# A two-layer gated cross-attention kernel: an earlier reciprocal and an earlier bank release in layer one, a rearranged VectorE chain at the end

## The chip, the cores and the metric

One Trainium2 chip, one of its cores. The metric is the device time of one execution in microseconds; a kernel's time is the median of several executions.

## What is computed

The input `x` has 4 batches of 256 tokens with 512 features; the context has 64 rows per batch. Four steps follow each other, each added to `x` after a tanh gate, each on a layer norm of `x`:

1. Layer 0 attention: 32 query heads and 8 key/value heads of 128 features. Keys and values come from the 64 context rows and the 256 tokens of the batch (320 keys). Queries and keys are RMS-normalised per head; softmax; output projection.
2. A mixture step: the softmax over 64 experts, its top 8 weights, and a weighted mix of expert rows.
3. Layer 1 attention: the same with the 64 context rows alone as keys.
4. A linear layer 512 to 512 on inputs and weights rounded to a 4-bit float grid with a power-of-two scale for each block of 32 ("MXFP4"), plus a bias.

```python
x = x + tanh(g_xattn[0]) * L0_xattn(layernorm(x), ctx)
x = x + tanh(g_ffn[0])   * L0_ffn(layernorm(x))
x = x + tanh(g_xattn[1]) * L1_xattn(layernorm(x), ctx, mask)
x = x + tanh(g_ffn[1])   * L1_ffn(layernorm(x))     # out = q4(x) @ q4(w).T + bias
```

## The kernel before, in words

Each engine has one instruction stream that is written out by hand; engines meet by counting semaphores (`wait(engine, semaphore, value)`, `.then_inc`). Exact float32 products are made of three fp32r matmuls (`three`, lines 303 to 307: low times high, high times low, high times high), so a tensor exists as a high and a low part. The high part is a cast on ScalarE, the low part a subtraction on VectorE.

An attention layer has 8 groups (one key/value head and four query heads each) of 8 slots. Slot `s` of group `g` is unit `u = 8g + s`: one batch (`s // 2`) and one pair of heads (`s % 2`). `run_slots` walks over groups and slots; a software pipeline runs in each slot: scores of unit `u`, transposes and value products of unit `v = u-1`, the output product of tile `t = u-3`, the query projection of step `k = u+4`, and key/value projections of batch `n` of the next group (tiles 0 and 1 in even slots, the context tile 2 in slots 3 and 7, `context_slot`). The last units, for which `k` or `n` no longer exist, have shorter slots.

Layer 0, one slot of `attn_pe` on TensorE: scores 0 and 1, transposes of the normalised probabilities (`transposes(v, s, [0, 1])`, line 569, which waits for `pn_ready` of GpSimd), the query projection into `q_bank` (`project_q`, by way of lines 305 to 307), key transposes, the third transposes (line 573), scores 2 and 3, the output product into `d_bank`, the value products into `o_bank`, the sums for the query norm (line 370), the key/value projections into `q_bank` and `d_bank`. Ahead of the query projection TensorE waits for `kv_free`, which counts the key/value tiles that VectorE is through with; in an even slot it wants all three tiles of the batch before. The third of them ends with line 951 (`vc_lo`), which reads SBUF alone.

Layer 0, one slot of `attn_dve` on VectorE: the row maxima of scores 0 and 1 (`biases([0, 1])`, lines 831 and 835), the low parts of the transposes (854), the low part of the queries (889), the first reciprocal (`inverse_sum(0)`, line 844), low parts of keys, third transposes (859), `biases([2, 3])`, the query sums (`query_parts`, lines 338 and 341), the output's accumulation into `xs` (915; in the last 8 tiles also batch-norm statistics, 919), the second reciprocal (`inverse_sum(1)`, line 844 again), the low part of the attention output (929), query variance (386), and for key/value tiles the raw key copy (941) and the low parts (943, or 950 and 951 for the context tile). Each reciprocal lets GpSimd scale two heads' probabilities (lines 509 and 511); ScalarE makes the exponentials with their row sums (729, with an accumulator read each).

Layer 1 (`attn1_*`): scores of a unit are four groups of two 128-column matmuls (1112), in which the key's high part fills columns 0 to 63 and its low part columns 64 to 127; ScalarE copies the second half out (1258), VectorE adds it (1349), scales (1353), takes the maximum (1358); ScalarE takes exponentials (1295), VectorE sums (1389) and inverts (1392), GpSimd scales (1047), TensorE transposes (1172), ScalarE and VectorE split (1302, 1397). Beside this, `vw` (context values times output weights) is split by lines 1284 and 1378.

The end: tiles 0 to 7 go in four pairs through `pair_stats`, `pair_units` (1644 to 1657), `pair_steps` (1664 to 1667), and the rounding by an added and subtracted constant and the scale: `pair_rounded_pool` (1672 to 1676) on GpSimd for pairs 0 and 1, `pair_rounded` (1681 to 1684) on VectorE for pairs 2 and 3. TensorE transposes a tile (1733), ScalarE copies it (1740), TensorE makes the product (1747) and adds the bias (1748), VectorE adds the result to `xs` (1711), and SyncE writes the tile to HBM.

Of the kernel before, what the change touches and what calls it, by code (L numbers as in the profile page):

```python
# [32 lines left out]
def build(nc, x, ctx_in, mask, g_xattn, g_ffn, wq, wo, wkv, qn, kn, rw, rb, eb, fw, fb, out):  # L33
    with ExitStack() as ctx:
# [154 lines left out]
        class Layer:  # L189
            def __init__(self, l):  # L190
# [35 lines left out]
                self.kv_free = s("kv_free")  # L226
                self.k_step = s("k_step")
# [20 lines left out]
        def context_slot(s):  # L248

            return s in (3, 7)  # L250

# [43 lines left out]
        def output_bank(t):  # L295

            return s_bank[0] if isinstance(t, int) and t == UNITS - 1 else d_bank

# [242 lines left out]
        def attn_pe(pe, L):  # L541
# [80 lines left out]
            def slot(g, s):  # L622
# [22 lines left out]
                if exists(k, UNITS):  # L645
# [4 lines left out]
                    if not filling(g):  # L650
                        wait(pe, L.kv_free, n * 3 + (0 if even else 1), NB * 3)
# [165 lines left out]
        def attn_dve(dve, L):  # L817
            def slot(g, s):
# [86 lines left out]
                last = at(g, s, LAST, 7)  # L905
                if last:
                    inverse_sum(1)
                    moe_normalize(dve)
# [13 lines left out]
                if not last:  # L922
                    inverse_sum(1)
# [94 lines left out]
        def attn1_pool(pool, L):  # L1018
            def slot(g, s):
# [47 lines left out]
                if at(g, s, GROUPS, 2):  # L1067
                    pair_rounded_pool(pool, 1)
                    pair_rstd(pool, 3)
            run_slots(pool, slot)  # L1070

        def attn1_pe(pe, L):
            misc = o_bank[1]

            def slot(g, s):
# [26 lines left out]
                if exists(u, UNITS):  # L1102
# [122 lines left out]
        def attn1_act(act, L):  # L1225
            misc = o_bank[1]

            def slot(g, s):
# [25 lines left out]
                if exists(u, UNITS):  # L1254
# [63 lines left out]
        def attn1_dve(dve, L):  # L1318
            misc = o_bank[1]

            def slot(g, s):
# [22 lines left out]
                if exists(u, UNITS):  # L1344
                    dve.wait_ge(L.s_low, u + 1)
# [3 lines left out]
                    dve.tensor_tensor(raw[:, :, 0, :], raw[:, :, 0, :], x4, ALU.add).then_inc(L.dve_step, 1)  # L1349
                    dve.wait_ge(L.dve_step, u * 3 + 1)  # L1350
# [6 lines left out]
                    dve.wait_ge(L.dve_step, u * 3 + 2)  # L1357
# [238 lines left out]
        BESIDE_POOL = range(1, POOL_PAIRS + 1)  # L1596
# [72 lines left out]
        def pair_rounded_pool(pool, p):  # L1669
            v, a = qv[:, p, :, :], qa[:, p % 2, :, :]  # L1670
# [5 lines left out]
            pool.tensor_tensor(blocks(xqb[:, p % 2, :, :]), blocks(v), wide(1, p), ALU.mult).then_inc(fq_pool, 1)  # L1676

        def pair_rounded(dve, p):
            v, a = qv[:, p, :, :], qa[:, p % 2, :, :]
# [446 lines left out]
```

## Time and profile before

| | |
|---|---|
| median of three runs | 1403.86 us (1401.22 to 1405.86) |
| the profiled execution, its own time | 1408.42 us |
| its span, first to last instruction | 1406.6 us |
| TensorE busy | 1323.4 us, 94% |
| VectorE busy | 1050.8 us, 75% |
| ScalarE busy | 820.9 us, 58% |
| GpSimd busy | 828.5 us, 59% |
| mean granted TensorE clock | 0.975 of full |

Layer 0 takes the stretch to about 870 us, layer 1 that to about 1372 us; the linear layer's rounding and products end the run. A busy share is an average over stages; a wait in a view is the time that an engine sat idle before an instruction, with the engine and line that ended it.

### The profile page before, as it was taken

To read this page: it belongs to the slowest core of one execution; us is meant where nothing else is said; L and a number is where in the kernel's file an instruction comes from. 1 tells how busy PE (TensorE), PEld (TensorE's weight loads), DVE (VectorE), ACT (ScalarE), POOL (GpSimd) and SP (SyncE) were. 2 spreads that over 40 slices of the span, in tenths; PEclk is the share of its full clock that TensorE was granted. 3 is DMA by queue.
4 is the path that set the end of the run, shared out by engine and by line. 5 is a ranking of instruction groups with operands and counts; after the bars stand their busy time and mean duration, and the time that the engine had idled before them with its cause. 6 is when DMAs were issued, how large, how long until landed. Compare 5 with 4: busy or idle time off the path is not lost.

```text
span 1406.6 us, 25980 instructions
## 1 busy us (share of the span) xinstructions
PE 1323.4 (94%) x7400; PEld 1125.6 (80%) x7400; DVE 1050.8 (75%) x2627; ACT 820.9 (58%) x2186; POOL 828.5 (59%) x1028
## 2 busy tenths in 40 slices
PE   6899999999999999999999989899999999999965
PEld 5778888888888888888888777677888888888852
DVE  7676777777767777777677766679777877777898
ACT  3455555555555555555555553476677777777741
POOL 6475474574564664664754454357767667667543
PEclk9999999999999999999999998799999999999976
DMA  4010010010010110110110010111111112111001
GB/s 129 9 61 16 1 61 16 22 38 15 28 39 7 37 30 7 37 30 7 38 37 15 24 44 11 38 45 44 55 45 52 46 36 67 45 35 55 8 1 60
DMA packets 27878, 49.01 MB, mean 35 GB/s; under 512 B 4145, under 2 KB 4401, under 8 KB 27826
## 3 DMA queue, kind: packets, MB, share of 16 engines
q1 hardware_dynamic: 27826, 48.38, 10.9%
q8 instruction: 25, 0.41, 0.1%
q14 instruction: 27, 0.22, 0.1%
HBM read 46.27 MB, written 2.10 MB: 34 GB/s over the span
## 4 chain that ended last, share of the span: by engine, by line
PE 68%; DVE 17%; issue 6%; ACT 5%; POOL 4%; DMA 0%; DVEq 0%; SPq 0%; ACTq 0%; POOLq 0%
PE q_bank L305 9%; PE q_bank L307 8%; PE q_bank L306 8%; PE d_bank L305 5%; PE d_bank L307 5%; PE d_bank L306 5%; PE o_bank L305 3%; PE s_bank L1112 3%; PE o_bank L307 3%; PE o_bank L306 3%; PE t_bank L569 3%; DVE nmx L831 2%; PE s_bank L305 2%; PE s_bank L306 2%; PE s_bank L307 2%
## 5 line engine op out<-in xcount | busy, mean ns | idle before, releaser
L509 POOL TENSOR_TENSOR probs<-probs,rs 128x512 f32<-128x512 f32 x128 | 133.6, 1044 | 297.6 <-DVE rs L844 297.6
L729 ACT ACTIVATE probs<-s_bank,nb,rq 128x320 f32<-128x320 f32 x256 | 156.6, 617 | 171.9 <-DVE nb L835 171.9
L305 PE MATMUL q_bank<-xT_lo,wq_hi 128*128 128x512 f32 x480 | 194.9, 406 | 7.1 <-DVE vc_lo L951 5.3
L307 PE MATMUL q_bank<-xT_hi,wq_hi 128*128 128x512 f32 x480 | 188.4, 393 | 0.0
L306 PE MATMUL q_bank<-xT_hi,wq_lo 128*128 128x512 f32 x480 | 187.6, 391 | 0.0
L321 POOL TENSOR_TENSOR rq<-rq_var,mhalf 128x8 f32<-128x8 f32 x64 | 106.0, 1657 | 91.9 <-DVE rq_var L389 76.3
L889 DVE TENSOR_TENSOR qT_lo<-q_bank,qT_hi 128x512 fp32r<-128x512 f32 x60 | 41.5, 692 | 120.9 <-ACT sq L356 120.9
L305 PEld LDWEIGHTS q_bank<-xT_lo,wq_hi 128*128 128x128 f32 x480 | 90.5, 189 | 31.7 <-DVE vc_lo L951 8.0
L831 DVE TENSOR_REDUCE nmx<-s_bank 128x1 f32<-128x320 f32 x256 | 113.1, 483 | 2.5
L307 PEld LDWEIGHTS q_bank<-xT_hi,wq_hi 128*128 128x128 f32 x480 | 90.4, 188 | 20.5
L306 PEld LDWEIGHTS q_bank<-xT_hi,wq_lo 128*128 128x128 f32 x480 | 90.8, 189 | 17.5
L305 PE MATMUL d_bank<-wo_lo,oT_hi 128*128 128x512 f32 x252 | 100.5, 399 | 1.5 <-POOL wo_lo L471 1.3
L307 PE MATMUL d_bank<-wo_hi,oT_hi 128*128 128x512 f32 x252 | 99.1, 393 | 0.0
L306 PE MATMUL d_bank<-wo_hi,oT_lo 128*128 128x512 f32 x252 | 99.0, 393 | 0.0
L741 ACT CAST pT_hi<-t_bank 128x512 fp32r<-128x512 f32 x128 | 68.9, 591 | 48.5 <-PE t_bank L569 48.5
L1378 DVE TENSOR_TENSOR vw_lo<-o_bank,vw_hi 64x512 fp32r<-64x512 f32 x128 | 87.6, 685 | 4.9 <-ACT vw_hi L1284 3.3
L305 PE MATMUL s_bank<-kT_lo,qT_hi 128*128 128x320 f32 x256 | 86.4, 338 | 0.5 <-DVE qT_lo L889 0.5
L854 DVE TENSOR_TENSOR pT_lo<-t_bank,pT_hi 128x512 fp32r<-128x512 f32 x128 | 82.1, 682 | 0.8 <-ACT pT_hi L741 0.8
L1284 ACT CAST vw_hi<-o_bank 64x512 fp32r<-64x512 f32 x128 | 74.5, 582 | 10.5 <-PE o_bank L307 9.6
L1384 DVE TENSOR_TENSOR qT_lo<-q_bank,qT_hi 128x512 fp32r<-128x512 f32 x60 | 41.5, 692 | 52.2 <-ACT sq L361 51.9
L1289 ACT CAST qT_hi<-q_bank 128x512 fp32r<-128x512 f32 x60 | 35.2, 586 | 76.8 <-PE q_bank L307 76.8
L306 PE MATMUL s_bank<-kT_hi,qT_lo 128*128 128x320 f32 x256 | 78.9, 308 | 0.0
(372 smaller groups left out, 4301.2 us busy)
## 6 DMA issues: line engine op xcount, KB each, us to landing
raw_a<-in_wq SPq DMA_DIRECT2D x64, 256.0 KB, 2.6
raw_a<-in_wkv SPq DMA_DIRECT2D x32, 256.0 KB, 2.7
raw_o<-in_wo SPq DMA_DIRECT2D x32, 256.0 KB, 2.7
raw_o<-in_wo SPq DMA_DIRECT2D x8, 512.0 KB, 3.8
raw_a<-in_wo SPq DMA_DIRECT2D x8, 512.0 KB, 3.4
xs<-in_x SPq DMA_DIRECT2D x8, 256.0 KB, 4.9
out<-xs SPq DMA_DIRECT2D x8, 256.0 KB, 2.1
fwv<-in_fw SPq DMA_DIRECT2D x4, 256.0 KB, 2.6
```

What stands on the lines that cost most here:

```text
L305: pe.matmul(dst, lhs[0], rhs[1], start=start, stop=False)
L306: pe.matmul(dst, lhs[1], rhs[0], start=False, stop=False)
L307: return pe.matmul(dst, lhs[0], rhs[0], start=False, stop=stop)
L321: pool.tensor_tensor(rq[:, head:head + 2, half * 4:half * 4 + 4], rq_var[:, :, :].rearrange("p t h -> p h t"), mhalf[:, :].rearrange("p (h ...
L509: pool.tensor_tensor(p2[:, :, 0:256], p2[:, :, 0:256], r2.to_broadcast([P, 2, 256]), ALU.mult)\
L569: mm = pe.transpose(bank[:, c * P:(c + 1) * P], probs[:, par, c, j * P:(j + 1) * P], ident[:, :])
L729: act.activation(probs[:, par, j, 0:320], s_bank[j % 2][:, 0:320], ACT.Exp, bias=nb[:, par, j:j + 1], scale=rq[:, head, tile:tile + 1], ac ...
L741: act.copy(pT[0][:, j, :], bank[:, :]).then_inc(L.t_hi, 1)
L831: dve.tensor_reduce(nmx[:, par, j:j + 1], s_bank[j % 2][:, 0:320], AX.X, ALU.max, negate=True)\
L854: dve.tensor_tensor(pT[1][:, j, :], bank[:, :], pT[0][:, j, :].bitcast(F32), ALU.subtract)\
L1284: ins = act.copy(hi, o_bank[0][rows, :])
L1378: ins = dve.tensor_tensor(lo, o_bank[0][rows, :], hi.bitcast(F32), ALU.subtract)
```

## The change

Five edits.

- Layer 0, TensorE: in even slots the query projection waits for two tiles of the batch before (`n*3 - 1`). After a context slot it also waits for a new semaphore `c_read`, which the raw key copy of the context tile raises. In odd slots the value is the same as before.
- Layer 0, VectorE: `inverse_sum(1)` stands ahead of the output's accumulation in every slot.
- Layer 1, last four units (`summed`): the scores are three accumulating matmuls of 64 columns (high-low, low-high products into the same columns), so the copy 1258 and the addition 1349 go; the exponentials have a row sum, so the reduction 1389 goes.
- The linear layer: tile 5 is rounded on GpSimd, tiles 4, 6 and 7 one by one on VectorE, with the units of pair 3 ahead of tile 4; pair 3 works in PSUM as pairs 1 and 2 do.
- The linear layer's products begin with the bias, which no longer waits for the tile; tile 7 is transposed behind product 6.

```diff
@@ attn_pe, ahead of project_q @@
                     if not filling(g):
-                        wait(pe, L.kv_free, n * 3 + (0 if even else 1), NB * 3)
+                        wait(pe, L.kv_free, n * 3 - (1 if even else -1), NB * 3)
+                        if even and context_slot((s - 1) % SLOTS):
+                            wait(pe, L.c_read, context_tiles(g, s), GROUPS * 2)
                     project_q(g, k, s)
@@ attn_dve @@
                 query_parts(dve, L, g, s)
-                last = at(g, s, LAST, 7)
-                if last:
+                if not at(g, s, GROUPS, 1):
                     inverse_sum(1)
+                if at(g, s, LAST, 7):
                     moe_normalize(dve)
...
                 if at(g, s, LAST, 6):
                     stats(dve, 1, [0])
-                if not last:
-                    inverse_sum(1)
...
-                            dve.tensor_copy(k_raw[:, i, :], src[:, 0:HD])
+                            ins = dve.tensor_copy(k_raw[:, i, :], src[:, 0:HD])
+                            if i == 2:
+                                ins.then_inc(L.c_read, 1)
@@ attn1_pe; summed(u) is u >= UNITS - 4 @@
+                        if summed(u):
+                            mm = three(pe, s_bank[par][:, j * P:j * P + CTX],
+                                       [q[:, 2 * hp + (pos + b) % 2, tok:tok + P] for q in qT],
+                                       [kT1[:, b, i, :] for i in range(2)], True, True)
+                            continue
@@ attn1_act @@
-                if exists(u, UNITS):
+                if exists(u, UNITS) and not summed(u):
 
                     act.wait_ge(L.s_mm, u + 1)
...
-                        ins = act.activation(pn1[:, par, j, :], sc1[:, par, j, :], ACT.Exp, bias=nmx[:, par, j:j + 1])
+                        ins = act.activation(pn1[:, par, j, :], sc1[:, par, j, :], ACT.Exp, bias=nmx[:, par, j:j + 1],
+                                             accum_out=sm[:, par, j:j + 1] if summed(u) else None)
@@ attn1_dve @@
-                    dve.wait_ge(L.s_low, u + 1)
+                    dve.wait_ge(L.s_mm if summed(u) else L.s_low, u + 1)
...
+                    if summed(u):
+                        dve.wait_ge(L.exp_done, u - 1)
+                    else:
+                        dve.tensor_tensor(raw[:, :, 0, :], raw[:, :, 0, :], x4, ALU.add).then_inc(L.dve_step, 1)
+                        dve.wait_ge(L.dve_step, u * 3 + 1)
...
-                    dve.tensor_reduce(sm[:, par, :], pn1[:, par, :, :], AX.X, ALU.add).then_inc(L.dve_step, 1)
-                    dve.wait_ge(L.dve_step, u * 3 + 3)
+                    if not summed(u):
+                        dve.tensor_reduce(sm[:, par, :], pn1[:, par, :, :], AX.X, ALU.add).then_inc(L.dve_step, 1)
+                        dve.wait_ge(L.dve_step, u * 3 + 3)
@@ the linear layer @@
-        BESIDE_POOL = range(1, POOL_PAIRS + 1)
+        BESIDE_POOL = range(1, PAIRS)
...
         def pair_rounded_pool(pool, p):
+            tiles = slice(1, 2) if p == POOL_PAIRS else slice(0, 2)
...
-        def pair_rounded(dve, p):
+        def tile_rounded(dve, t):
...
             pair_stats(dve, 3)
-            for p in range(POOL_PAIRS, PAIRS):
-                pair_units(dve, p)
-                if p == POOL_PAIRS:
-                    result(0)
-                    result(1)
-                pair_steps(dve, p)
-                pair_rounded(dve, p)
+            pair_units(dve, 2)
+            result(0)
+            result(1)
+            pair_steps(dve, 2)
+            pair_units(dve, 3)
+            tile_rounded(dve, 4)
+            pair_steps(dve, 3)
+            tile_rounded(dve, 6)
+            tile_rounded(dve, 7)
             for t in range(2, TILES):
                 result(t)
...
             def product(t):
+                wait(pe, ffn_done, t - 5)
+                pe.matmul(ffn_bank[t % 6][:, :], ones_b[:, :], fb_rows[:, :], start=True, stop=False)
                 pe.wait_ge(fq_copied, t + 1)
-                wait(pe, ffn_done, t - 5)
```

GpSimd calls `pair_rounded_pool(pool, 2)` behind `pair_rstd(pool, 3)`, its last step in the kernel before.

## Rows read from the trace of the kernel before

**Rows 1.** Busy time by stretch: PE, PEld, DVE, ACT, POOL, then PE's clock.

```profile
56.00:795.00 739.00, 721.39 (x4096) 623.28 (x4095) 529.50 (x1318) 416.23 (x1187) 423.60 (x590) 1.00 0.08 26
...
1337.00:1406.60 69.60, 40.84 (x163) 24.38 (x162) 62.36 (x130) 21.13 (x49) 29.62 (x28) 0.72 0.08 31
```

**Rows 2.** TensorE's waits in layer 0, 60 to 870 us: total, times, longest.

```profile
PE t_bank L569 <- POOL probs L509: 8.0, 17, 1.1
...
PE q_bank L305 <- DVE vc_lo L951: 4.3, 15, 0.5
```

**Rows 3.** Timeline around an odd slot's end in layer 0: start, duration, instruction.

```profile
423.68 0.19 ACT L729 ACTIVATION_READ_ACCUMULATOR probs<-s_bank,nb,rq 128x1 f32 x1
423.77 0.61 ACT L729 ACTIVATE probs<-s_bank,nb,rq 128x320 f32<-128x320 f32 x1
...
424.39 0.74 DVE L915 SCALAR_TENSOR_TENSOR xs<-d_bank,tgx,xs 128x512 f32<-128x512 f32 x1
...
425.05 0.16 DVE L844 RECIPROCAL rs<-sm 128x2 f32<-128x2 f32 x1
...
425.28 1.04 POOL L509 TENSOR_TENSOR probs<-probs,rs 128x512 f32<-128x512 f32 x1 [2.69 <-DVE rs L844]
...
425.59 0.69 DVE L929 TENSOR_TENSOR oT_lo<-o_bank,oT_hi 128x512 fp32r<-128x512 f32 x1 [0.38 <-ACT oT_hi L781]
...
426.46 1.09 PE L569 MATMUL t_bank<-ident,probs 128*128 128x128 f32 x8 [0.43 <-POOL probs L509]
...
427.14 0.28 DVE L951 TENSOR_TENSOR vc_lo<-vc_raw,vc_dup 64x128 fp32r<-64x128 f32 x1
```

**Rows 4.** Timeline around the start of an even slot behind a context slot, layer 0.

```profile
401.39 1.03 PE L569 MATMUL t_bank<-ident,probs 128*128 128x128 f32 x8
...
401.85 0.29 DVE L941 COPY k_raw<-q_bank 128x128 f32<-128x128 f32 x1 [1.24 <-ACT vc_raw L806]
...
402.39 0.28 DVE L951 TENSOR_TENSOR vc_lo<-vc_raw,vc_dup 64x128 fp32r<-64x128 f32 x1
...
402.73 0.50 PE L305 MATMUL q_bank<-xT_lo,wq_hi 128*128 128x512 f32 x1 [0.31 <-DVE vc_lo L951]
```

**Rows 5.** Timeline in unit 60 of layer 0, TensorE and VectorE.

```profile
807.02 1.09 PE L569 MATMUL t_bank<-ident,probs 128*128 128x128 f32 x8 [1.10 <-POOL probs L509]
...
808.33 1.29 DVE L854 TENSOR_TENSOR pT_lo<-t_bank,pT_hi 128x512 fp32r<-128x512 f32 x2 [0.19 <-ACT pT_hi L741]
```

**Rows 6.** Timeline of units 61 and 62 of layer 1, VectorE and ScalarE.

```profile
1345.53 0.41 DVE L1349 TENSOR_TENSOR s_bank<-s_bank,sc 128x256 f32<-128x256 f32 x1
...
1347.32 1.06 ACT L1295 ACTIVATE pn<-sc,nmx 128x64 f32<-128x64 f32 x4 [1.26 <-DVE nmx L1358]
...
1348.61 0.42 DVE L1389 TENSOR_REDUCE sm<-pn 128x4 f32<-128x256 f32 x1
...
1351.42 1.17 ACT L1284 CAST vw_hi<-o_bank 64x512 fp32r<-64x512 f32 x2 [0.84 <-PE o_bank L307]
...
1352.69 1.38 DVE L1378 TENSOR_TENSOR vw_lo<-o_bank,vw_hi 64x512 fp32r<-64x512 f32 x2
```

**Rows 7.** Timeline of TensorE in the mixture step: matmuls of 64 columns, cold clock.

```profile
873.22 6.93 PE L1907 MATMUL q_bank<-qf,xf 128*128 128x64 f32 x32
```

**Rows 8.** Groups of VectorE instructions, 1337 to 1406.6 us: busy us, mean ns.

```profile
L1681 DVE TENSOR_TENSOR qv<-qv,qa 128x1024 f32<-128x1024 f32 x2 | 2.5, 1226 | 0.1
...
L1801 DVE TENSOR_TENSOR fwv<-fwv,fwa 128x512 f32<-128x512 f32 x1 | 0.7, 695 | 0.0
```

**Rows 9.** Timeline of the linear layer's end, all engines.

```profile
1384.19 1.33 POOL L1621 TENSOR_TENSOR rstd<-mv,mhalf 128x2 f32<-128x2 f32 x1
...
1385.52 1.23 DVE L1681 TENSOR_TENSOR qv<-qv,qa 128x1024 f32<-128x1024 f32 x1
...
1398.52 0.74 DVE L1711 SCALAR_TENSOR_TENSOR xs<-o_bank,tgf,xs 128x512 f32<-128x512 f32 x1
...
1403.44 0.75 DVE L1711 SCALAR_TENSOR_TENSOR xs<-s_bank,tgf,xs 128x512 f32<-128x512 f32 x1 [0.39 <-PE s_bank L1748]
```

More of the change, by code:

```diff
@@ L226, in __init__ @@
                 self.kv_free = s("kv_free")
+                self.c_read = s("c_read") if l == 0 else None
                 self.k_step = s("k_step")
@@ L250, in context_slot, with context_tiles @@
             return s in (3, 7)
+        def context_tiles(g, s):
+            return g * 2 + (3 if s else 2)
         def key_tile(g, s, i):
@@ L297, in output_bank, with summed, steps1 @@
             return s_bank[0] if isinstance(t, int) and t == UNITS - 1 else d_bank
+        LAST_FOUR = UNITS - HPG
+        def summed(u):
+            return isinstance(u, int) and u >= LAST_FOUR
+        def steps1(u):
+            return u * 3 - 2 * (u - LAST_FOUR) if summed(u) else u * 3
         def output1_bank(t):
@@ L1069, in slot @@
                     pair_rstd(pool, 3)
+                    pair_rounded_pool(pool, 2)
             run_slots(pool, slot)
@@ L1356, in slot @@
                     ins.then_inc(L.dve_step, 1)
-                    dve.wait_ge(L.dve_step, u * 3 + 2)
+                    dve.wait_ge(L.dve_step, steps1(u) + (1 if summed(u) else 2))
                     dve.tensor_reduce(nmx[:, par, :], x4, AX.X, ALU.max, negate=True).then_inc(L.nb_ready, 1)
@@ L1669, in pair_rounded_pool @@
         def pair_rounded_pool(pool, p):
-            v, a = qv[:, p, :, :], qa[:, p % 2, :, :]
+            tiles = slice(1, 2) if p == POOL_PAIRS else slice(0, 2)
+            v, a = qv[:, p, tiles, :], qa[:, p % 2, tiles, :]
+            unit = am[:, p, 1, tiles.start * NBLK:tiles.stop * NBLK].unsqueeze(2)
             pool.wait_ge(r_ready, p + 1)
@@ L1675, in pair_rounded_pool @@
             pool.wait_ge(q_step, 2 * p + 2)
-            pool.tensor_tensor(blocks(xqb[:, p % 2, :, :]), blocks(v), wide(1, p), ALU.mult).then_inc(fq_pool, 1)
-        def pair_rounded(dve, p):
-            v, a = qv[:, p, :, :], qa[:, p % 2, :, :]
+            wait(pool, fq_mm, 2 * (p - 1))
+            pool.tensor_tensor(blocks(xqb[:, p % 2, tiles, :]), blocks(v),
+                               unit.to_broadcast([P, (tiles.stop - tiles.start) * NBLK, QBLK]), ALU.mult).then_inc(fq_pool, 1)
+        def tile_rounded(dve, t):
+            p, i = t // 2, t % 2
+            v, a = qv[:, p, i, :], qa[:, p % 2, i, :]
+            unit = am[:, p, 1, i * NBLK:(i + 1) * NBLK].unsqueeze(2).to_broadcast([P, NBLK, QBLK])
             dve.wait_ge(r_ready, p + 1)
@@ L1683, in pair_rounded @@
             dve.wait_ge(fq_mm, 2 * (p - 1))
-            dve.tensor_tensor(blocks(xqb[:, p % 2, :, :]), blocks(v), wide(1, p), ALU.mult).then_inc(fq_dve, 1)
+            dve.tensor_tensor(row_blocks(xqb[:, p % 2, i, :]), row_blocks(v), unit, ALU.mult).then_inc(fq_dve, 1)
         def bias_parts(pool):
@@ L1726, in ffn_transpose @@
             p = i // 2
-            if p < POOL_PAIRS:
+            if p < POOL_PAIRS or i == 5:
                 pe.wait_ge(fq_pool, p + 1)
             else:
-                pe.wait_ge(fq_dve, p - POOL_PAIRS + 1)
+                pe.wait_ge(fq_dve, {4: 1, 6: 2, 7: 3}[i])
             wait(pe, fq_copied, i - 1)
@@ L1743, in product @@
             def product(t):
+                wait(pe, ffn_done, t - 5)
+                pe.matmul(ffn_bank[t % 6][:, :], ones_b[:, :], fb_rows[:, :], start=True, stop=False)
                 pe.wait_ge(fq_copied, t + 1)
-                wait(pe, ffn_done, t - 5)
                 for c in range(NC):
-                    pe.matmul(ffn_bank[t % 6][:, :], xqT[:, t % 2, c, :], wfT[:, c, :], start=c == 0, stop=False)
-                pe.matmul(ffn_bank[t % 6][:, :], ones_b[:, :], fb_rows[:, :], start=False, stop=True).then_inc(ffn_mm, 1)
+                    mm = pe.matmul(ffn_bank[t % 6][:, :], xqT[:, t % 2, c, :], wfT[:, c, :], start=False, stop=c == NC - 1)
+                mm.then_inc(ffn_mm, 1)
             pe.wait_ge(fb_ready, 4)
@@ L1752, in ffn_pe @@
                 ffn_transpose(pe, t)
-                ffn_transpose(pe, t + 1)
+                if t < TILES - 2:
+                    ffn_transpose(pe, t + 1)
                 if t == 2:
@@ L1756, in ffn_pe @@
                 product(t)
+                if t == TILES - 2:
+                    ffn_transpose(pe, t + 1)
                 product(t + 1)
```

2 lines of the change are left out of this document (removed).

## The prediction, made before the changed kernel was run

> **What bounds the kernel now.** I read the busy time by stretch first. In 56 to 795 us, nearly all of layer 0, TensorE is busy 721.4 of 739 us at the full clock, VectorE 529.5 [rows 1]. So TensorE sets the time there, and only what shortens TensorE's own waits, at most 17.6 us in that stretch, can count. In the last 69.6 us it is the other way round: TensorE 40.8, VectorE 62.4, granted clock 0.72 [rows 1]. There every VectorE instruction on the way to the last tile counts.
>
> Second, TensorE's waits in layer 0. Two lines lead and the change is aimed at both: the transposes wait 8.0 us in 17 places for GpSimd's scaled probabilities, and the query projection 4.3 us in 15 places for `vc_lo` of VectorE [rows 2]. 8.6 and 5.3 us, 18 and 16 places, are the sums over the whole run; of the extra ones the first lies at 57 us in layer 0, the other I don't count.
>
> Third, the timeline shows why. At the end of a non-context odd slot VectorE goes on with the accumulation at 424.39. The exponential that starts at 423.77 is the last; its accumulator read ends 0.09 behind it as the one before did (423.68 + 0.19), at 424.47. But the second reciprocal comes at 425.05, GpSimd starts at 425.28, TensorE's transposes at 426.46 after 0.43 of idleness [rows 3]. After a context slot the raw key copy ends at 402.14, TensorE's transposes at 402.42, and the projection starts only at 402.73, since it waits for `vc_lo`, which ends at 402.67 [rows 4].
>
> **The second reciprocal ahead of the accumulation.** It can start when the exponentials are done, 424.50, instead of 425.05: 0.55 earlier, and GpSimd and the transposes with it. That covers the 0.43. This wait stands with 0.42 to 0.43 in 12 slots (the first at 170 us, the last at 733 us, once in each half group, s = 2 and 6): 5.1 us. Four more of 0.61, 0.35, 0.34 and 0.69 us give 0.55 at most each: 1.8. The 1.10 us at 807.02 is another matter: there VectorE is full, and its pT_lo at 808.33 had been held by the transposes for only 0.19 [rows 5], so I give 0.1. A last one of 0.41 gives 0.3. Sum 7.3; bounds 0 (each wait is replaced by another of its length) and 8.6 [rows 2].
>
> Cost: VectorE now stands at the reciprocal till 424.50 instead of going on at 424.39, so the accumulation ends some 0.2 later with the reciprocal's 0.1. What is queued behind it is the low part of the attention output, which waits 0.38 for ScalarE anyway [rows 3] (0.27 in even slots). That idleness is the cover; were it gone, 0.1 to 0.2 in each of 60 slots would be VectorE time, not TensorE's, which has another 200 us to spare [rows 1]. In units 60 to 62 there are no query sums to fill the time, and VectorE waits longer at the reciprocal, but the accumulation there has to wait for TensorE about as long. Zero.
>
> **The bank release.** Behind a context slot the projection now waits for 402.14 instead of 402.67, and TensorE is free at 402.42: the whole 0.31 goes [rows 4]. The waits of this kind (0.19 to 0.50 us in the 15 places) sum to 4.3 [rows 2], and VectorE's order is untouched, so I take all. In the slots s = 2 and 6 `vc_lo` ended at 427.42, just before the transposes did (426.46 and 1.09 more) [rows 3]; without this edit the gain of the reciprocal would have been lost to it, with it the wait is for nothing. Bounds 0 and 5.3. One more semaphore wait on TensorE in 16 slots costs nothing that a row shows.
>
> Layer 0 together: 11.6 us. Everything after it starts from what layer 0 leaves, so this passes through.
>
> **Scores summed on TensorE, last four units.** VectorE loses an addition of 0.41 (0.46 to the next instruction) and a reduction of 0.42 (0.46) in each [rows 6]: 3.7 us at most. But the exponentials now carry four accumulator reads. A read moves the next exponential by 0.09, though it lasts 0.19 [rows 3]; so the four exponentials of 1.06 [rows 6] end 0.36 later (bounds 0.36 and 0.8). ScalarE's cast of the transposes follows them, and pT_lo waits for it: from the maximum to pT_lo it is 2.4 before and 1.94 + 0.36 = 2.3 after. The reduction's 0.46 shrinks to 0.1 in units 60 to 62 and in unit 63, where 2.1 stood, it turns into a loss of 0.2.
>
> The addition's 0.46 stands until something else holds VectorE. It does in unit 62: `vw_hi` ends on ScalarE at 1352.59 and VectorE takes it at 1352.69 [rows 6], a slack of 0.1. `vw_hi` waits for TensorE, which waits for GpSimd behind unit 60 and so gains about 0.5 only, and TensorE now has 12 matmuls where it had 8. A matmul of 64 columns takes 6.93 / 32 = 0.22 us at the lower clock [rows 7], 4 more cost 0.87 there and about half of that at the full clock. So unit 62 ends between 0.1 later and 0.8 earlier than before, and unit 63 adds 0.46 - 0.2. I take 0.5 us of gain, bounds -0.3 and 3.
>
> **Rounding by tiles.** From the end of `pair_steps(2)` at 1385.52 VectorE rounded pair 2, made units and steps of pair 3, and rounded it: until result 2 starts at 1398.52, 13.0 us [rows 9]. A rounding instruction of 1024 columns is 1.23 us, one of 512 columns 0.70 [rows 8], so six of the first (7.4) become nine of the second (6.3, less 0.06 each where the next doesn't wait); tile 5's three go to GpSimd. Tile 7 is ready 1.1 us earlier, and tile 6 another 2.1 before it, so that its transposes, copy and product lie beside tile 7's rounding. Behind the last rounding the old order took 1403.44 - 1398.52 = 4.9 us to the last result [rows 9]: two tiles through TensorE. The new one takes five results before the last, 5 x 0.66 = 3.3, or one tile through TensorE, about 3.2 at the lower clock. 1.1 + 1.6 = 2.7; if TensorE is still at tile 6 at the lower clock, 2.1. I take 2.4, bounds 0.5 and 3.5. GpSimd's share is three operations of 512 columns at 1.04 [rows 3], 3.1 to 3.5 us from 1385.5 on, while VectorE makes pair 3's units (3.5 us): just done when tile 4's turn comes. The bias ahead of the product lies in the wait for the copy; it is in the 1.6.
>
> Two instructions may also stand in each other's way: GpSimd's power of pair 3 took 1.33 us from 1384.19 and ended at 1385.52, the moment when VectorE's first rounding step began [rows 9]; the rows can't tell whether one held the other. The Trainium skill, SBUF — State Buffer, Who interferes with whom, says more: a VectorE instruction with two SBUF inputs and a GpSimd one that reads SBUF block each other for their whole length. By that, a GpSimd rounding that runs late would hold tile 4, and the sum would be up to 1 us less. No row of before shows such a pair at once, and the sum above does without it.
>
> **The sum.** 7.3 + 4.3 + 0.5 + 2.4 = 14.5 us. The profiled execution took 1408.42 with a span of 1406.6, so it would become 1393.9 and 1392.1; it lies 4.6 above the median of three runs, 1403.86, from which I count: **1389.4 us**.
>
> **Rivals.**
>
> A: the waits of layer 0 move. TensorE comes earlier to its next waits (the third transposes, the query sums, `wo_lo`) and stands there, since the chain maximum, exponential, reciprocal, GpSimd has its own length. For it: in unit 60 this is what the rows show [rows 5]. Against it: in the other slots VectorE and ScalarE wait for TensorE again in each slot. Half of layer 0's gain gone: 1403.9 - 5.8 - 2.9 = 1395.2. With all of it gone only the tail is left: 1401.
>
> B: the tail gives what its instruction count says, 3 instead of 0.5: 1387.
>
> C, slower: the wait at the reciprocal becomes the bound. VectorE stands until the exponentials are done in every slot; the accumulation, the attention output's low part and so TensorE's next output product come late. It decides where that wait exceeds the idleness of 0.27 to 0.38 behind it. The wait is 0.1 by [rows 3]; were it 1.0, each of 60 slots lost some 0.65, of which TensorE would see about half: 1389.4 + 20 = 1409. Nothing in the rows makes the exponentials so late.
>
> D: the release does nothing because `c_read` comes as late as `kv_free` did. It would have to be 0.5 later than the copy's end [rows 4]: 1393.7.
>
> **How the numbers follow.** Forecast 0.70, A 0.17 (a third of that with nearly all gone), B 0.05, C 0.03, D 0.05. The range reaches from B with the upper bound of layer 0 to beyond half of A: 1384.5 to 1397.5. A measurement of this kernel can tell about 0.3%, 4.2 us, from no change: faster 0.92, same 0.05, slower 0.03.
>
> **What would show it.** In the changed profile: the wait of the transposes (569) for GpSimd about 1 us in all, that of the projection for `vc_lo` gone, and none for the key copy; the reciprocal ahead of the accumulation with 0.1 of idleness before it; a group of layer 0 shorter by 1.4 us; in the last units no 1349 and 1389, but idleness on VectorE before `vw_lo` of unit 62 and before pT_lo; the last result 1.3 to 1.9 us closer to the last rounding. I am wrong if layer 0's busy share of TensorE does not rise, or if another line takes over with more than 4 us of waits.

## The result: 1378.3 us, 25 us faster where 14.5 were forecast

| | median us | executions |
|---|---|---|
| changed kernel | 1378.3 (1377.9 to 1382.4) | 4 |
| kernel before, same chip | 1403.4 (1401.2 to 1405.9) | 4 |
| ratio | 0.9827, 95% [0.9802, 0.9852] | |

The gain is 25 us, with an interval of 21 to 28. The sign was right. The size was not: 1378.3 lies below the range of 1384.5 to 1397.5. The profiled execution of the changed kernel took 1382.38 with a span of 1380.6, 26.0 less than that of before.

The busy time by stretch in the changed kernel (PE, PEld, DVE, ACT, POOL, PE's clock), beside [rows 1]:

```profile
56.00:785.00 729.00, 723.73 (x4157) 633.11 (x4157) 539.14 (x1337) 421.72 (x1201) 430.97 (x599) 1.00 0.09 27
1320.00:1380.60 60.60, 35.94 (x146) 21.61 (x145) 52.15 (x109) 19.75 (x52) 30.69 (x29) 0.73 0.09 35
```

In layer 0 (the title's "layer one") TensorE is idle for 5.3 of 729 us where it was for 17.6 of 739. That is 12.3 us less idleness, about what was forecast for layer 0 (11.6). Yet unit 58 comes 22.0 us earlier in this pair of executions. The idle time does not hold the whole gain. TensorE's waits, 60 to 870 us, beside [rows 2]:

```profile
PE t_bank L588 <- DVE pT_lo L871: 8.4, 5, 2.2
...
PE d_bank L320 <- POOL wo_lo L486: 0.6, 2, 0.3
...
PE t_bank L584 <- POOL probs L524: 0.3, 1, 0.3
```

Both leading waits are gone: the one for GpSimd's probabilities fell from 8.0 to 0.3, the one for `vc_lo` (15 places) has no row. The wait for `pT_lo`, 5.4 us in 5 places before, is the one that grew; it leads now. In the chain that ended last TensorE now has 80% (68% before) and VectorE 11% (17%).

### The profile page after: what moved, and what is told of

Same layout as the page of the kernel before. It is cut to its first block, busy times and chain, and to the rows that moved or that the text cites. A ratio compares the mean times of both kernels' runs of the same rounds, so it can differ in the third digit from the quotient of the medians.

```text
span 1380.6 us, 26032 instructions
## 1 busy us (share of the span) xinstructions
PE 1311.2 (95%) x7414; PEld 1127.2 (82%) x7416; DVE 1048.7 (76%) x2622; ACT 819.8 (59%) x2198; POOL 832.5 (60%) x1031
## 4 chain that ended last, share of the span: by engine, by line
PE 80%; DVE 11%; POOL 3%; ACT 3%; issue 3%; DMA 0%; SPq 0%; DVEq 0%; POOLq 0%; ACTq 0%
PE q_bank L320 9%; PE q_bank L322 9%; PE q_bank L321 9%; PE d_bank L320 7%; PE d_bank L321 7%; PE d_bank L322 7%; PE o_bank L320 4%; PE o_bank L322 4%; PE o_bank L321 4%; PE t_bank L584 4%; PE s_bank L1135 3%; PE s_bank L320 3%; PE s_bank L322 3%; PE s_bank L321 3%; PE t_bank L389 2%
## 5 line engine op out<-in xcount | busy, mean ns | idle before, releaser
L320 PE MATMUL d_bank<-wo_lo,oT_hi 128*128 128x512 f32 x252 | 101.7, 404 | 0.7 <-POOL wo_lo L486 0.6
L321 PE MATMUL d_bank<-wo_hi,oT_lo 128*128 128x512 f32 x252 | 100.1, 397 | 0.0
L322 PE MATMUL d_bank<-wo_hi,oT_hi 128*128 128x512 f32 x252 | 99.9, 396 | 0.0
L1307 ACT CAST vw_hi<-o_bank 64x512 fp32r<-64x512 f32 x128 | 74.5, 582 | 11.8 <-PE o_bank L322 10.8
L322 PE MATMUL s_bank<-kT_hi,qT_hi 128*128 128x320 f32 x256 | 79.4, 310 | 0.0
```

Source lines behind the costliest of these rows:

```text
L320: pe.matmul(dst, lhs[0], rhs[1], start=start, stop=False)
L321: pe.matmul(dst, lhs[1], rhs[0], start=False, stop=False)
L322: return pe.matmul(dst, lhs[0], rhs[0], start=False, stop=stop)
L1307: ins = act.copy(hi, o_bank[0][rows, :])
```

## How much is the clock, and how much is luck

Over all groups of runs below, the kernel before had 57 executions, from 1396.7 to 1407.7 us. They go with the mean granted clock: the six at 0.974 to 0.976 took 1405.7 to 1407.2, the four at 0.985 or 0.986 took 1396.7 to 1399.5. A straight line through the 57 falls 0.76 us per 0.001 and leaves 1.7 us of scatter. One place where the clock differs is the mixture step. There 32 matmuls of 64 columns took 6.93 us in the profiled execution of before [rows 7], and in an execution of another kernel (the changed one with one wait added, below) 3.68:

```profile
852.95 3.68 PE L1949 MATMUL q_bank<-qf,xf 128*128 128x64 f32 x32
```

The windows of 10 us around them, first of before, then of that other kernel:

```profile
870.00:880.00 10.00, 9.71 (x45) 8.91 (x45) 3.97 (x11) 3.43 (x6) 1.27 (x2) 0.50 0.01 2
```

```profile
850.00:860.00 10.00, 7.81 (x65) 7.10 (x66) 6.39 (x15) 5.40 (x10) 1.27 (x2) 1.00 0.01 2
```

The same matmuls ran at a granted clock of 0.50, the level of 1.2 GHz, in one and at 1.00, 2.4 GHz, in the other. In the two profiled executions of before and of the changed kernel both ran them at 0.50. That pair differs later. Between the mixture step and layer 1 both have some 7 us at 0.50, but in before these come some 4 us later in the program (907 to 914 us), where TensorE is busy nearly throughout. And from 980 to 988 us before's mean clock is 0.77 to 0.80, where the changed kernel has 1.00 at the same instructions. These two places make some 3.5 of the 26.0 us of this pair.

Over the 14 profiled executions of this document the stretch from layer 0's last accumulation to layer 1's last takes 506.6 to 507.6 us in eight and 510.7 to 514.4 in six. Before is in the long kind (514.4), and so is the changed kernel, both times (510.7). Kernels with the old and with the new layer 0 stand in both kinds, so the difference is not an effect of the change. In four of the six long ones the 32 matmuls ran at 0.50, in the other two at 1.00, with the low clock later. What decides the level was not found. So the table below also gives each kernel at a clock of 0.980, each execution moved along that line, with the standard error of the mean. The runs came from three chips. At that clock the kernel before takes 1402.2, 1402.2 and 1403.4 us on them, a difference that the standard errors do not hold.

| kernel | executions | median | at clock 0.980 |
|---|---|---|---|
| before | 57 | 1402.9 | 1402.6 ± 0.2 |
| reciprocal alone | 12 | 1402.5 | 1402.8 ± 0.4 |
| release alone | 6 | 1388.3 | 1390.1 ± 0.4 |
| both of layer 0 | 5 | 1382.2 | 1383.7 ± 0.5 |
| both, released early in slots 2, 6 alone | 5 | 1390.8 | 1391.8 ± 0.4 |
| tail alone | 12 | 1398.9 | 1398.3 ± 0.4 |
| changed kernel, both groups of runs | 9 | 1378.4 | 1379.3 ± 0.1 |

At equal clock the change gives 23.3 us: 18.9 in layer 0, 4.4 behind it.

## Experiments: the parts one by one

**Reciprocal alone.** The kernel before with this edit and nothing else:

```diff
                 query_parts(dve, L, g, s)
-                last = at(g, s, LAST, 7)
-                if last:
+                if not at(g, s, GROUPS, 1):
                     inverse_sum(1)
+                if at(g, s, LAST, 7):
                     moe_normalize(dve)
...
-                if not last:
-                    inverse_sum(1)
```

> The kernel before with the second reciprocal ahead of the accumulation in layer 0 and nothing else. Theory P (the prediction's ledger: a stall is worth the idle time recorded before it, and the two edits of layer 0 have separate waits): 7.3 us faster, some 1396. Theory S (a stall is worth the difference from start to start, about 0.1 to 0.2 more than the recorded idle, and in slots 2 and 6 the projection stands at vc_lo right behind the transposes): the gain in slots 2 and 6 is lost to vc_lo, where the projection then shows 0.4 to 0.5 us of idle time before it; what is left are the single waits (1.5) and slot 3, whose query sums no longer wait since GpSimd is done earlier (0.4 to 0.5 in each of 8 groups): 4 to 6 us faster, and a loss of 1 to 2 in units 60 to 62.

Measured: 1402.46, ratio 1.0003 [0.9986, 1.0021]. No gain at all. TensorE's waits and its timeline in a slot 2:

```profile
PE q_bank L305 <- DVE vc_lo L949: 10.5, 28, 0.6
```

```profile
270.18 1.09 PE L569 MATMUL t_bank<-ident,probs 128*128 128x128 f32 x8
...
271.40 0.28 DVE L949 TENSOR_TENSOR vc_lo<-vc_raw,vc_dup 64x128 fp32r<-64x128 f32 x1
...
271.74 0.50 PE L305 MATMUL q_bank<-xT_lo,wq_hi 128*128 128x512 f32 x1 [0.47 <-DVE vc_lo L949]
```

The transposes' wait of 0.43 is gone, and the projection behind them now stands 0.47 for `vc_lo`: 28 such places instead of 15. Neither theory had the size: P lost all of its 7.3, and S's net 4 to 6 us did not come. Its loss in the last units did: 1.3 us from unit 58 to 63, by VectorE's reciprocals. Slot 3 turned out to be the matter of luck of the next section.

**Release alone** (`kv_free` and `c_read`, as in the change):

> The kernel before with the earlier release of the query bank (kv_free and c_read) and nothing else. Theory P: 4.3 us faster, some 1399. Theory S: 0.53 us in each slot 4 and 0.48 in each slot 0 (recorded as 0.31 and 0.23), so 7 to 8 us, and up to 0.17 in each slot 2 and 6, where the projection no longer stands at vc_lo: 7 to 10 us faster. In both the wait of the transposes in slots 2 and 6 stays at 0.43 recorded.

Measured: 1388.27, ratio 0.9908 [0.9882, 0.9933], 9 to 17 us faster, at equal clock 12.5; S had 7 to 10, P 4.3. The wait of the transposes stands as it was, while the projection follows without a wait (the second block; before needed 1.34 us from start to start here, [rows 4]):

```profile
PE t_bank L574 <- POOL probs L514: 8.0, 17, 1.1
```

```profile
294.36 1.04 PE L574 MATMUL t_bank<-ident,probs 128*128 128x128 f32 x8
295.17 0.49 PE L310 MATMUL q_bank<-xT_lo,wq_hi 128*128 128x512 f32 x1
```

**Both edits of layer 0:**

> The kernel before with both edits of layer 0, layer 1 and the linear layer as before. Theory P: 11.6 us faster, some 1392. Theory S: more than the two alone together, since vc_lo no longer takes back what the reciprocal gives in slots 2 and 6: 19 to 23 us faster, some 1382.

Measured: 1382.18, ratio 0.9850 [0.9823, 0.9877]. Theory S holds in kind: 0 and 12.5 alone, 18.9 together, where it had 19 to 23.

**The tail alone** (summed scores and rounding by tiles):

> The kernel before with the scores summed on TensorE in the last four units and the rounding by tiles, layer 0 as before. The prediction's ledger: 2.9 us faster (0.5 and 2.4). From the two profiles: 2.4 for the rounding and 0 to 0.2 for the summed scores, so 2.4 to 2.6. Rival: the 3.6 us that the changed kernel gained between the end of layer 0 and 1020 us hang on something that the summed scores brought in layer 1 (other code, other placement); then 6 us.

Measured: 1398.87, ratio 0.9983 [0.9964, 1.0001]; 4.3 at equal clock. The rival, some 6 us by other code in layer 1, is not borne out: from layer 0's last accumulation to layer 1's last this kernel takes 506.6, and kernels without the edit take 506.7 too. Its layer 0 is that of before, so it is a second look at the old order there. In it unit 58 came 4.3 us earlier than in the first, 1.3 of it within the first units and 3.0 after them. That made me look for what varies.

**Where each slot's time goes.** The distance from the start of one slot's first transposes to those of the next, read off TensorE's timeline, repeats to 0.05 us over the groups where one value is given. Us, groups 1 to 6:

| from slot to slot | before | reciprocal | release | both |
|---|---|---|---|---|
| 1 to 2 | 11.05 | 10.51 | 11.05 | 10.51 |
| 2 to 3 | 13.68 | 14.25 | 13.51 | 13.5 to 13.75 |
| 3 to 4 | 12.0 or 12.7 to 13.0 | 11.9 or 12.75 to 13.1 | 12.0 or 12.8 to 13.1 | 12.1 to 12.55 |
| 4 to 5 | 14.02 | 14.01 | 13.49 | 13.48 |
| 5 to 6 | 11.05 | 10.51 | 11.05 | 10.51 |
| 6 to 7 | 13.68 | 14.25 | 13.51 | 13.49 |
| 7 to 0 | 11.89 | 11.89 | 11.89 | 11.89 |
| 0 to 1 | 13.95 | 13.94 | 13.44 | 13.44 |
| a group | 101.3 or 102.2 | 101.3 or 102.2 | 99.9 or 100.9 | 99.2 |

The lower of the two values of before is that of its layer 0 in other profiled executions. A few groups lie between the two kinds.

This table settles the ledger. The reciprocal takes 0.54 off 1 to 2 and 5 to 6 and puts 0.57 onto the next stretch, through `vc_lo`. The release takes 0.51 to 0.53 off the stretches behind context slots (recorded as 0.23 and 0.31 of idleness) and 0.17 off the other two even slots, where nothing had been recorded. Together the release is worth 1.39 a group. With both edits the 0.54s stay. The 0.17 stands in these pairs, of before and of the changed kernel, 1.01 and 0.84 us from start to start and neither projection with a wait:

```profile
272.73 1.09 PE L569 MATMUL t_bank<-ident,probs 128*128 128x128 f32 x8 [0.43 <-POOL probs L509]
273.74 0.50 PE L305 MATMUL q_bank<-xT_lo,wq_hi 128*128 128x512 f32 x1
```

```profile
266.25 1.09 PE L584 MATMUL t_bank<-ident,probs 128*128 128x128 f32 x8
267.09 0.48 PE L320 MATMUL q_bank<-xT_lo,wq_hi 128*128 128x512 f32 x1
```

**Released early in slots 2 and 6 alone,** with the reciprocal moved:

```diff
-                        wait(pe, L.kv_free, n * 3 + (0 if even else 1), NB * 3)
+                        behind = even and context_slot((s - 1) % SLOTS)
+                        wait(pe, L.kv_free, n * 3 + (0 if behind else -1 if even else 1), NB * 3)
```

> The kernel before with the reciprocal ahead of the accumulation, and the bank released early only in slots 2 and 6; behind context slots (slots 4 and 0) the projection waits for vc_lo as before. Theory S: in slots 2 and 6 the 0.54 us are gained and no longer taken back, and 0.17 with them, less the 0.35 that slots 3 and 4 give back; slots 0 and 4 keep their 0.5: a group 100.1 to 100.3, that is 8 to 9 us less over layer 0, some 1393 or 1394. Theory P (each edit has its own waits and the reciprocal is worth 7.3): 1395.

Measured: 1390.75, ratio 0.9911 [0.9895, 0.9927], 10.8 us at equal clock, groups of 100.0 to 100.5. The groups are as S has them (100.1 to 100.3), the time is some 2 us beyond its 8 to 9. The long slots of the next section are gone here too, which S did not count.

## Experiments: the slot that has two lengths

In the old order 3 to 4 lasted some 12.0 us in some groups and 12.7 to 13.1 in others: six long ones of six in the profiled execution of before, five with the reciprocal alone, two with the tail alone, two with the release. A long one, in before:

```profile
287.79 2.55 POOL L471 TENSOR_TENSOR wo_lo<-raw_o,wo_hi 128x512 fp32r<-128x512 f32 x2
287.80 1.30 DVE L835 TENSOR_TENSOR nb<-nmx,rq 128x2 f32<-128x2 f32 x1
...
289.14 0.62 ACT L729 ACTIVATE probs<-s_bank,nb,rq 128x320 f32<-128x320 f32 x1 [0.88 <-DVE nb L835]
...
293.63 0.50 PE L305 MATMUL d_bank<-wo_lo,oT_hi 128*128 128x512 f32 x1 [0.27 <-POOL wo_lo L471]
...
296.68 0.41 PE L370 MATMUL o_bank<-part_sum,same_lane 128*128 128x32 f32 x2 [0.25 <-DVE part_sum L341]
```

`nb` multiplies two elements per lane and takes 0.16. Here it starts 0.01 us behind GpSimd's first subtraction (2.55 / 2 = 1.27 us) and ends when that does. The exponentials are late, ScalarE's next `wo_hi` behind them, GpSimd's second `wo_lo`, the output product, the query sums. Where `wo_lo` starts 0.01 us after `nb`, `nb` lasts 0.16 and the slot 11.9; this pair is of the kernel of the first experiment below, which has the old order too:

```profile
692.82 0.16 DVE L837 TENSOR_TENSOR nb<-nmx,rq 128x2 f32<-128x2 f32 x1
692.83 2.58 POOL L471 TENSOR_TENSOR wo_lo<-raw_o,wo_hi 128x512 fp32r<-128x512 f32 x2
```

What decides which of the two is first was not found. GpSimd's wait for the DMA of `raw_a` a slot earlier was 0.31 to 0.59 in the long groups of before, but 0.45 to 1.12 in the short groups of other kernels, and the two ranges overlap. The Trainium skill, SBUF — State Buffer, Who interferes with whom, says that a VectorE instruction with two SBUF inputs and a GpSimd instruction that reads SBUF block each other; this trace agrees, 1.30 against 0.16.

First I put GpSimd's step behind `nb` of its own slot:

```diff
                 if s == 2:
+                    if not isinstance(g, int) or 0 <= g < GROUPS:
+                        wait(pool, L.nb_ready, u * 2 + 1)
                     piece_o(g, 0)
```

> The kernel before, with one added wait: in slot 2 GpSimd begins the low part of the output weights only when VectorE's normalising factors nb of that slot are out. Theory C (collision: nb, a VectorE instruction on two SBUF operands that starts within 0.2 us behind GpSimd's subtraction, lasts 1.1 to 1.3 us instead of 0.16, and the slot then 13.6 to 13.85 instead of 13.1): nb lasts 0.16 to 0.3 in slot 2 of every group, all slots 1 to 2 last 13.1, a group 101.3 instead of 102.2; 2 to 4 us faster than the kernel before, some 1399, for the groups that collide there. Rival (the long nb is a wait for another engine, and its slot is long for another reason): nb stays long or the slot does, no gain. If GpSimd's delay of 0.2 us is what counts: 1 us slower.

Measured: 1402.1, ratio 0.9993 [0.9980, 1.0007], and three of six groups still long. The forecast of 2 to 4 us did not come, and the edit missed its mark: the `nb` that collides is that of slot 3, since VectorE is a slot ahead of GpSimd there. It says nothing on either theory. (The slot lengths in this expectation, 13.1 and 13.6 to 13.85, are not those from transposes to transposes of the table.) Then the right one, `u * 2 + 3`:

> The kernel before with the added wait one slot further, where the collision is: GpSimd begins the low part of the output weights (behind slot 2's work) only when VectorE's factors nb of slot 3 are out. Theory C (collision): nb of slot 3 lasts 0.16 to 0.4 us in every group, the stretch between the transposes of slots 3 and 4 lasts 12.0 to 12.2 in each instead of 12.7 to 12.9 in some, a group 101.3 to 101.5. Against the kernel before, in which three to six of six groups collide: 1.5 to 4 us faster, some 1399. Rival (the long nb is not GpSimd's doing): it stays long, no gain.

Measured: 1402.62 beside 1404.4, ratio 0.9980 [0.9966, 0.9993], 1 to 5 us faster. At equal clock that is 1400.8, 1.8 under the mean of the kernel before and 2.6 under its own chip's. `nb` of slot 3 lasts 0.16 in five groups and 0.22 in one, 3 to 4 lasts 12.2 or 12.3 in all, a group 101.4 to 101.7:

```profile
286.80 0.16 DVE L837 TENSOR_TENSOR nb<-nmx,rq 128x2 f32<-128x2 f32 x1
287.12 2.55 POOL L471 TENSOR_TENSOR wo_lo<-raw_o,wo_hi 128x512 fp32r<-128x512 f32 x2 [0.37 <-DVE nb L837]
```

So the collision is the cause of the long slots, and taking it out is worth 0.5 to 0.8 us in each, net of GpSimd's wait. In the changed kernel it did not happen:

```profile
281.30 0.16 DVE L852 TENSOR_TENSOR nb<-nmx,rq 128x2 f32<-128x2 f32 x1
...
281.78 2.54 POOL L486 TENSOR_TENSOR wo_lo<-raw_o,wo_hi 128x512 fp32r<-128x512 f32 x2
```

`nb` comes 0.48 ahead of `wo_lo`, in other groups 0.2 or 0.8; none of 48 groups (1 to 6 of each) in eight profiled executions with both edits (the one with the early release in slots 2 and 6 alone included) has the long `nb` there. It is not the only such place: `nb` of slot 5 lasts 0.94 or 0.95 in each of these groups, in before and in the changed kernel alike, with a GpSimd instruction that starts 0.11 ahead of it. What that costs was not tested. The same wait in the changed kernel should therefore be worth nothing:

> The same wait in the changed kernel. Theory C: nothing, since nb comes 0.4 us ahead of GpSimd's instruction there in nearly every group: within 0.5 us of the changed kernel (1379), groups 99.0 to 99.4.

Measured: 1378.8, 1380.0 at equal clock (the changed kernel has 1379.3); groups of 99.2 to 99.4. As expected.

And the changed kernel itself once more:

> The changed kernel itself once more, beside the others, since it had four executions only. At a granted clock of 0.980 some 1379.6; groups of layer 0 at 99.2, the span of its profiled execution with 32 matmuls of 64 columns at either 3.7 or 6.9 us in the mixture step, and the whole run 3 us apart by that.

Measured: 1379.91 (1377.3 to 1382.2), 1379.1 at equal clock, groups of 99.1 to 99.3. In its profiled execution the 32 matmuls took 3.68, and yet layer 0's last accumulation to layer 1's last took 510.7, 4.0 more than in the execution with the added wait (506.7), whose 32 matmuls took 3.68 as well. So the level at these matmuls alone does not sort the runs; here the clock stood low later, from 881 to 891 us.

## Experiments: what the changed kernel gives back

**The last units.** From unit 58 to 63 the changed kernel loses 2.2 of its 22.0 us. 1.3 of it, at unit 59 (whose transposes stand in the slot of unit 60), mostly undoes a lead of 1.1 that had come up between units 56 and 58: TensorE no longer waits 1.10 for the probabilities [rows 5], and waits 2.15 for `pT_lo` instead of 1.05, as the forecast had it. The rest lies in units 60 to 62. Order there, in the changed kernel:

```profile
800.94 0.17 DVE L852 TENSOR_TENSOR nb<-nmx,rq 128x2 f32<-128x2 f32 x1
...
802.54 0.17 DVE L861 RECIPROCAL rs<-sm 128x2 f32<-128x2 f32 x1 [1.44 <-ACT probs L746]
802.63 0.73 DVE L932 SCALAR_TENSOR_TENSOR xs<-d_bank,tgx,xs 128x512 f32<-128x512 f32 x1
```

The accumulation starts 1.69 behind `nb`. With the old order in these units:

```diff
-                if not at(g, s, GROUPS, 1):
+                early = exists(k, UNITS) or at(g, s, LAST, 7)
+                if early:
                     inverse_sum(1)
...
+                if not early:
+                    inverse_sum(1)
```

> The changed kernel, but in the last units of layer 0 that have no query sums (60 to 62) the second reciprocal stands behind the accumulation again. Theory L (the wait of 1.44 us at the reciprocal holds up the accumulation and the next normalising factors, and costs the 2.2 us that the shift loses between units 58 and 63): 1.5 to 2.2 us faster than the changed kernel, some 1376.5, with the loss between units 58 and 63 gone in the trace. Rival (what the prediction says: the accumulation had to wait for TensorE as long): no difference in the trace between units 58 and 63.

```profile
800.81 0.16 DVE L852 TENSOR_TENSOR nb<-nmx,rq 128x2 f32<-128x2 f32 x1
...
801.94 0.75 DVE L933 SCALAR_TENSOR_TENSOR xs<-d_bank,tgx,xs 128x512 f32<-128x512 f32 x1 [0.97 <-PE d_bank L322]
...
803.34 0.15 DVE L861 RECIPROCAL rs<-sm 128x2 f32<-128x2 f32 x1
```

It starts 1.13 behind. The loss from 58 to 63 is 1.4 instead of 2.2, so the order costs 0.8, half of the least that theory L had and more than the nothing of its rival. In the time it doesn't show: 1382.47, or 1380.0 ± 0.6 at equal clock.

**Slot 2.** Both edits together give back some 0.3 us a group in 2 to 3 and 3 to 4. In the changed kernel:

```profile
274.19 1.04 POOL L462 TENSOR_TENSOR wq_hi<-raw_a,ones 128x512 fp32r<-128x512 f32 x1 [0.48 <-DMA raw_a<-in_wq]
...
274.30 0.95 DVE L852 TENSOR_TENSOR nb<-nmx,rq 128x2 f32<-128x2 f32 x1
...
276.70 0.73 DVE L932 SCALAR_TENSOR_TENSOR xs<-d_bank,tgx,xs 128x512 f32<-128x512 f32 x1
...
277.49 0.39 PE L320 MATMUL d_bank<-wkv_lo,xT_hi 128*128 128x256 f32 x1
```

`nb` of slot 2 now meets another GpSimd instruction (0.95). The accumulation ends at 277.43 and TensorE's key projection starts at 277.49, 0.20 behind the start of the matmul before it, where in slot 6 it is 0.12; its first three matmuls then take 0.46 instead of 0.36. That is 0.18 in all, and the stretch is 13.65 where 6 to 7 is 13.49. By the program this projection waits for the accumulation, which frees `d_bank`. No wait row shows the hold: the modelled end of the matmul before (277.29 and 0.28 more) lies behind 277.49. Groups where that `nb` is shorter have 13.5 here and mostly 12.5 in the next stretch, the same sum within 0.2.

**Summed scores taken back,** and both of these at once:

> The changed kernel with the scores of the last four units of layer 1 as before (copy, addition and reduction are back). Prediction: 0.5 us slower. Theory from the aligned profiles: the sums on TensorE gave 0.1 to 0.2 us, since 12 matmuls stand at the lower clock where 8 stood, so 0 to 0.2 slower. Bounds of the prediction: from 0.3 faster to 3 slower. The time can't tell these apart, the distance from the last stretch of layer 1 to its last accumulation in the trace can.

> Both of the last two edits together: a candidate beside the changed kernel. If theory L holds and the summed scores are worth 0.2: 1.5 to 2 us faster than the changed kernel.

Measured: 1379.58 and 1380.24 (1380.8 and 1380.6 at equal clock, against 1379.3). Neither beats the changed kernel, and theory L's 1.5 to 2 us for the two together did not come. In the traces, unit 59's reciprocal to layer 1's last accumulation is 40.2 to 40.5 us in five kernels with summed scores, and either 40.5 to 40.6 or 41.1 to 41.3 in the nine without. These two levels go with when the granted clock rises from 0.50 to 1.00 in the last two units: some 8 us ahead of that accumulation in the two traces of the shorter kind that I looked at, some 6 in two of the longer. Gain 0.0 to 1.0; forecast 0.5. Unit 62 of the changed kernel:

```profile
1324.54 0.26 PE L320 MATMUL s_bank<-kT,qT_hi 128*128 128x64 f32 x1
...
1326.74 0.40 PE L322 MATMUL s_bank<-kT,qT_hi 128*128 128x64 f32 x1
...
1327.18 0.86 DVE L1380 SCALAR_TENSOR_TENSOR sc<-s_bank,rq,bmask 128x64 f32<-128x64 f32 x4 [0.64 <-PE s_bank L322]
...
1329.83 1.39 DVE L1405 TENSOR_TENSOR vw_lo<-o_bank,vw_hi 64x512 fp32r<-64x512 f32 x2 [1.33 <-ACT vw_hi L1307]
```

Twelve matmuls at the lower clock take 2.4 us, VectorE stands 0.64 for them and 1.33 for `vw_hi` behind: the place and the mechanism of the forecast. The accumulator reads moved the exponentials by 0.09 to 0.10 each, as it had them.

**The rounding.** The linear layer's end in the changed kernel, then the old one's last result (both edits of layer 0):

```profile
1364.68 1.05 POOL L1707 TENSOR_TENSOR xqb<-qv,am 128x512 bf16<-128x512 f32 x1
1365.38 0.90 DVE L1715 TENSOR_TENSOR qv<-qv,qa 128x512 f32<-128x512 f32 x1
1366.32 0.69 DVE L1716 TENSOR_TENSOR qv<-qv,qa 128x512 f32<-128x512 f32 x1
...
1373.33 0.69 DVE L1718 TENSOR_TENSOR xqb<-qv,am 128x512 bf16<-128x512 f32 x1
...
1376.58 1.40 DVE L1745 SCALAR_TENSOR_TENSOR xs<-s_bank,tgf,xs 128x512 f32<-128x512 f32 x2
```

```profile
1377.02 0.75 DVE L1718 SCALAR_TENSOR_TENSOR xs<-s_bank,tgf,xs 128x512 f32<-128x512 f32 x1 [1.38 <-PE s_bank L1755]
```

From layer 1's last accumulation to the end of the last result the old order takes 27.5 to 27.7 us in four kernels and 28.6 in three, the new one 25.0 in all seven. In the old one the last result waits for two tiles through TensorE, 0.39 in [rows 9] and 1.38 here, by the clock. In the new one that wait is gone (the last two results follow each other without idleness), so the clock no longer matters. Gain 2.5 to 3.6, by the clock. The new order loses 0.15 of it again between the last result and the end of the run (2.58 us instead of 2.43), so 2.3 to 3.5 are left; forecast 2.4. The bias ahead of the product and the later transposes of tile 7 were in each of these kernels, so what they give of it is not known.

## Why the prediction was right in kind and wrong in size

- **The step that failed: "The waits of this kind (0.19 to 0.50 us in the 15 places) sum to 4.3"**, the bank release sized by recorded idleness. It measured 12.5. The idle time is counted from the modelled end of the matmul before, which by these pairs lies 0.1 to 0.25 behind the point where the next could have started. By starts, [rows 4] has 402.73 - 401.39 = 1.34 from transposes to projection, where the pair takes 0.79 to 0.85 when nothing holds it: the stall is 0.5, not 0.31. And in slots 2 and 6, [rows 3], the forecast had `vc_lo` end just before the transposes and gave it no price of its own; it held the projection by 0.17 even before, without a wait row. By starts, eight groups of 1.39 are 11.1. Of the 1.4 that are left, fewer collisions may be a part (two long slots of six in its profiled execution, against the 11 of 18 below); that is argued, not shown.
- **The second reciprocal's term, "Sum 7.3",** was nearly right as a size and wrong as a term of its own. Alone it is 0 (1402.8 against 1402.6), on top of the release 6.4 (1390.1 to 1383.7). The coupling through `vc_lo` was stated and its direction is right; the ledger would have been safer with one price for the pair. The 0.54 by starts (recorded 0.43) times 16 is 8.6, less some 0.3 a group in slots 2 and 3, is 6.2.
- **Not forecast: the collision in slot 3.** Of 18 groups in three profiled executions with the old layer 0, 11 had it (six, two and three of six), at 0.7 to 0.9 each, so some 2 to 5 us in a whole run. It is a term that the forecast put at nothing: "No row of before shows such a pair at once" was a wrong reading, since the row was in the trace (`nb` at 1.30 beside 0.16). For the tail, where the forecast looked for it, tile 4's first rounding step took 0.90 beside GpSimd's, 0.69 alone: 0.2 us and not up to 1. The two instructions overlap by 0.35, so this pair shows a hold of 0.21, less than the overlap.
- **"Zero" for units 60 to 62** was 0.8: what the accumulation waited for TensorE (0.97) is less than what it now waits behind the reciprocal.
- **Summed scores 0.5, rounding 2.4**: 0.0 to 1.0, and 2.3 to 3.5 by the clock. Both lie within their bounds; the 2.9 of the two together measured 4.4 at equal clock (4.3 alone).
- **The cover for the reciprocal's wait** was put at VectorE's low part alone. TensorE waits for the same accumulation through `d_bank`. It costs 0.2 in slot 2 of some groups.
- **Rivals.** A's mechanism is what the reciprocal alone does in full, and what unit 59 shows. C's stands in units 60 to 62 only. D is excluded: from 60 to 870 us no row has the projection wait for VectorE.
- **What was to be seen** came for the most part: one wait of 0.3 instead of 8.0, none for `vc_lo`, TensorE's share up from 97.6 to 99.3% in the stretch. A group is shorter by 2.1, or 3.0 where it had collided, not by 1.4. By its letter one sign of being wrong came too, a line with more than 4 us of waits at the head: `pT_lo` with 8.4. It had 5.4 before, so it took back 3.0, in the last units alone.

The sum by what was measured at equal clock: release 12.5, reciprocal on top of it 6.4, tail 4.4, together 23.3 against 14.5. The 25 of the result are 1.7 more; with so few executions, the clock of each can make that much. Open are what sets the granted clock, what decides which of `nb` and `wo_lo` is first, and how the gain by the collisions (some 2 to 5 us) divides over single executions, since only one execution of each kernel was profiled.

## What to carry to other kernels

Price a stall of TensorE from start to start against the same pair where it isn't held, not by the idle time before it, and look for holds that leave no idle row. Price edits of one wait chain as a set, since one alone can be worth nothing and the pair 19. Where a slot repeats, list its length over all groups first: two lengths were a race between engines here, and a tiny instruction that lasts as long as its neighbour on GpSimd is its mark. Whether it costs anything is then read from the slots' lengths.

## What was not expected of the hardware

- A VectorE product of two elements per lane took 1.30 us instead of 0.16 when it started 0.01 us behind a GpSimd subtraction of 1.27, and ended with it. 0.01 us in the order of the two decided over 0.7 to 0.9 us of the slot.
- One program's executions spread over 11 us (1396.7 to 1407.7), and go with the mean granted clock, 0.974 to 0.986. In the profiled ones the same stretch, from the end of layer 0 to the end of layer 1, took 506.6 to 514.4 us.
- The same 32 matmuls of 64 columns: 6.93 us at 0.50, 3.68 at 1.00, a ratio of 1.9.
